# Normalising on ScalarE, with a bias from GpSimd and one more pipeline round, in the two mixing feed-forwards

### Which function is being tuned?

```python
def _layernorm(x, axis=-1, eps=1e-05):
    m = jnp.mean(x, axis=axis, keepdims=True)
    v = jnp.var(x, axis=axis, keepdims=True)
    return (x - m) / jnp.sqrt(v + eps)

def _L0_ffn_ref(x, W_r, W_k, W_v, mu_r, mu_k):
    x_prev = jnp.concatenate([jnp.zeros((B, 1, C), x.dtype), x[:, :-1, :]], axis=1)
    xr = mu_r * x + (1.0 - mu_r) * x_prev
    xk = mu_k * x + (1.0 - mu_k) * x_prev
    r = jax.nn.sigmoid(jnp.einsum('btc,dc->btd', xr, W_r))
    k = jnp.einsum('btc,dc->btd', xk, W_k)
    k_act = jnp.square(jax.nn.relu(k))
    return r * jnp.einsum('btc,dc->btd', k_act, W_v)

x = L0_attn_x                                   # (16, 512, 128) float32
x = x + 0.5 * _L0_ffn_ref(_layernorm(x), ...)
x = x + _L0_attn_ref(_layernorm(x), ...)
x = x + 0.5 * _L0_ffn_ref(_layernorm(x), ...)
...                                             # nine more sublayers of layers 1 to 3
```

### What was edited?

ScalarE computes the normalised values as x times rstd plus a bias, and GpSimd makes that bias, minus mean times rstd, in two operations of 128x4 elements. VectorE no longer normalises. The normalisation has lag 1 on ScalarE and stands last in its list; the transposition and the copy have lag 2, mix, products and activations lag 3, value product and addition lag 4, each one more than before. Ahead of its statistics VectorE waits until all sequences up to the one two before are normalised.

```diff
--- before.py
+++ after.py
@@ -259,7 +259,8 @@
     ph = Phase(nc, f"mix{k.phase}")
     norm = Norm(ph, k, x, pad=1)
     s = ph.signals("pad_zeroed difference_made mixed gate_done key_done gate_ready key_relued key_ready "
-                   "value_done gated added")
+                   "value_done gated added shift_steps shift_made")
+    shift = ph.sb("shift", [P, 2, BLK])
     diff = ph.sb("diff", [P, T])
     xr = [ph.sb(f"xr{j}", [P, T]) for j in range(2)]
     xk = [ph.sb(f"xk{j}", [P, T]) for j in range(2)]
@@ -302,11 +303,19 @@
                 xs = x[:, bass.ds(i * BLK, BLK), :]
                 nc.vector.tensor_tensor(xs, xs, gated[:], ALU.add).then_inc(s.added, 1)
 
-            pipelined(dve, k.seqs, [(0, on(dve, norm.dve_statistics)), (2, mix), (3, add), (0, on(dve, norm.dve_normalise))])
+            def statistics(i, par):
+                at_least(dve, norm.s.normalised, (i - 1) * BLK)
+                norm.dve_statistics(dve, i, par)
+            pipelined(dve, k.seqs, [(0, statistics), (3, mix), (4, add)])
 
         @block.gpsimd
         def _(pool):
-            pipelined(pool, k.seqs, [(0, on(pool, norm.pool))])
+            def shifts(i, par):
+                pool.wait_ge(norm.s.rstd_made, i + 1)
+                nc.gpsimd.tensor_tensor(shift[:, par, :], norm.mv[:, par, :, 0], norm.rstd[:, par, :], ALU.mult).then_inc(s.shift_steps, 1)
+                pool.wait_ge(s.shift_steps, i + 1)
+                nc.gpsimd.tensor_tensor(shift[:, par, :], k.zero[:].broadcast_to([P, BLK]), shift[:, par, :], ALU.subtract).then_inc(s.shift_made, 1)
+            pipelined(pool, k.seqs, [(0, on(pool, norm.pool)), (0, shifts)])
 
         @block.tensor
         def _(pe):
@@ -327,7 +336,7 @@
                 for b in range(BLK):
                     last = nc.tensor.matmul(ps_value[:, b, :], key[par][:, b * P:(b + 1) * P], wv, start=True, stop=True)
                 last.then_inc(s.value_done, 1)
-            pipelined(pe, k.seqs, [(3, value), (1, on(pe, norm.pe)), (2, products)])
+            pipelined(pe, k.seqs, [(4, value), (2, on(pe, norm.pe)), (3, products)])
 
         @block.scalar
         def _(act):
@@ -343,7 +352,13 @@
 
                 at_least(act, s.gated, (i - 1))
                 nc.scalar.activation(gate[par][:], ps_gate[:], ACT.Sigmoid).then_inc(s.gate_ready, 1)
-            pipelined(act, k.seqs, [(1, on(act, norm.act)), (2, activate)])
+            def normalise(i, par):
+                act.wait_ge(s.shift_made, i + 1)
+                at_least(act, norm.s.transposed, i - 1)
+                for b in range(BLK):
+                    nc.scalar.activation(norm.n[par][:, b:b + 1, :], x[:, bass.ds(i * BLK + b, 1), :], ACT.Identity,
+                                         bias=shift[:, par, b:b + 1], scale=norm.rstd[:, par, b:b + 1]).then_inc(norm.s.normalised, 1)
+            pipelined(act, k.seqs, [(2, on(act, norm.act)), (3, activate), (1, normalise)])
     ph.close()
```

### What does the profiler show before the change?

One profiled execution on the slowest core, in us unless ns is written; L12 is line 12 of the kernel. 1 busy time (PEld: TensorE's weight loads), 2 busy tenths in 40 slices (PEclk: granted clock), 3 DMA queues, 4 the chain that ended last, 5 costly groups with the idle time before them and its releaser, 6 DMA issues. The chain is left out here.

```text
span 5669.4 us, 107261 instructions
## 1 busy us (share of the span) xinstructions
PE 4429.9 (78%) x37817; PEld 2768.4 (49%) x37817; DVE 3847.6 (68%) x10079; ACT 2403.2 (42%) x4553; POOL 1815.3 (32%) x2360
## 2 busy tenths in 40 slices
PE   4699999688860876666956588998565999788998
PEld 3122222366430874445735334444344777566776
DVE  6688888576967435886778577775785555575553
ACT  3488887410530124440022266666222444223443
POOL 2455554211437001331144344442443110361110
PEclk9699999988985567667977699999777999888999
DMA  1222221000341543100000133231000000000001
GB/s 43 51 50 47 51 54 37 6 2 9 133 150 42 156 102 77 33 22 11 1 0 0 30 61 56 58 62 28 0 0 20 1 0 1 1 1 1 0 0 31
DMA packets 211004, 202.65 MB, mean 36 GB/s; under 512 B 26115, under 2 KB 188543, under 8 KB 209967
## 3 DMA queue, kind: packets, MB, share of 16 engines
q1 hardware_dynamic: 210607, 197.46, 14.8%
HBM read 119.15 MB, written 72.88 MB: 34 GB/s over the span
## 5 line engine op out<-in xcount | busy, mean ns | idle before, releaser
L542 DVE TENSOR_REDUCE rotary_maxima<-rotary_ps_s 128x1 f32<-128x512 f32 x1024 | 643.7, 682 | 116.7 <-PE rotary_ps_s L708 114.8
L783 ACT ACTIVATE rotary_probs<-rotary_ps_s 128x512 f32<-128x512 f32 x1024 | 552.5, 596 | 126.2 <-PE rotary_ps_s L722 123.7
L2210 DVE SCALAR_TENSOR_TENSOR x<-moe_ps_out,moe_weights,x 128x128 f32 (+1 forms) x1024 | 285.5, 344 | 457.6 <-PE moe_ps_out L2251 430.0
L539 DVE CUSTOM_DVE_ANT_0 alibi_masked<-alibi_ps_s,alibi_added_mask 128x128 f32<-128x128 f32 (+3 forms) x1024 | 450.0, 487 | 197.0 <-PE alibi_ps_s L708 191.1
L2251 PEld LDWEIGHTS moe_ps_out<-w_moe_w,moe_hidden 128*128 128x128 f32 x4096 | 495.0, 192 | 108.2 <-issue 80.4
L2251 PE MATMUL moe_ps_out<-w_moe_w,moe_hidden 128*128 128x128 f32 x4096 | 500.6, 275 | 0.0
L2300 ACT ACTIVATE moe_hidden<-moe_ps_hidden,w_moe_b 128x512 f32<-128x512 f32 x512 | 345.5, 687 | 360.0 <-PE moe_ps_hidden L2238 348.2
L2238 PE MATMUL moe_ps_hidden<-moe_z,w_moe_w 128*128 128x512 f32 x1024 | 488.2, 599 | 0.0
L783 ACT ACTIVATE alibi_probs<-alibi_ps_s 128x512 f32<-128x512 f32 (+3 forms) x1024 | 394.3, 440 | 190.8 <-PE alibi_ps_s L730 185.7
L217 POOL TENSOR_TENSOR moe_rstd<-moe_meanvar,eps 128x4 f32<-128x4 f32 x64 | 12.8, 200 | 906.2 <-DVE moe_meanvar L190 906.2
L708 PE MATMUL rotary_ps_s<-rotary_k_stack,rotary_q_stack 64*128 64x512 bf16 x1024 | 250.1, 403 | 51.9 <-DMA rotary_k_stack<-rotary_parts 27.0
(11 more groups left out here) (488 smaller groups left out, 10135.6 us busy)
## 6 DMA issues: line engine op xcount, KB each, us to landing
rotary_parts<-rotary_part SPq DMA_DIRECT2D x96, 128.0 KB, 2.2
rotary_q_stack<-rotary_parts SPq DMA_DIRECT2D x192, 64.0 KB
rotary_k_stack<-rotary_parts SPq DMA_DIRECT2D x192, 64.0 KB
convolve_bands<-in_filters SPq DMA_DIRECT2D x192, 64.0 KB, 2.6
alibi_parts<-alibi_part SPq DMA_DIRECT2D x96, 128.0 KB, 2.3
alibi_q_stack<-alibi_parts SPq DMA_DIRECT2D x192, 64.0 KB
alibi_k_stack<-alibi_parts SPq DMA_DIRECT2D x192, 64.0 KB
delta_kq<-convolved SPq DMA_DIRECT2D x16, 512.0 KB, 3.6
```

What stands on the lines that cost most here:

```text
L539: v.tensor_tensor_reduce(masked[u % 4][:, 0:keys_of(blk)], scores, added_mask[:, T - keys_of(blk):], 1.0, -3e38, ALU.add, ALU.max, to).the ...
L542: v.tensor_reduce(to, scores, AXIS.X, ALU.max).then_inc(s.max_made, 1)
L783: nc.scalar.activation(probs[u % 8][:, 0:T - lo], ps_s2[(j - 2 + u) % 3][:, 0:T - lo], ACT.Exp).then_inc(s.exp_made, 1)
L2210: v.scalar_tensor_tensor(xb, ps_out[e % 2][:, b:b + 1, :], weights[par][:, b, e:e + 1], xb, ALU.mult, ALU.add).then_inc(s.added, 1)
```

### How long did it take before?

| what | value |
|---|---|
| time before, median of 3 runs | 5683.07 us (5675.04 to 5703.88) |
| the profiled execution's own time | 5671.16 us |
| its span | 5669.4 us |
| granted TensorE clock, mean | 0.852 |
| VectorE busy, 60 to 116 us, within the first mixing phase | 53.08 of 56.00 us |
| TensorE matmuls busy, same stretch | 36.23 us |
| ScalarE busy, same stretch | 22.82 us |
| GpSimd busy, same stretch | 15.51 us |

### What happened to the run time?

The kernel now needs 1.8% more time.

The changed kernel takes 5781.86 us (median of 4 runs, 5770.74 to 5804.14), against 5679.06 us for the kernel before in the same comparison. The ratio is 1.0177, with a 95% interval of 1.0134 to 1.0221: 1.8% slower. Run again later, it was 1.0164 times the kernel before (1.0141 to 1.0187).

What follows compares the result with a forecast made beforehand. VectorE bounds the mixing stages at 5.87 us a round; a chain of waits makes it 8.1, 2.3 us more in about 12 rounds, 27 us a stage, plus 3 minus 2 at the ends: two stages about 57 us, 5740 us, range 5718 to 5768.

Steps and rivals of the forecast that it cites:

- What bounds the kernel: First mixing stage: VectorE sets the pace, 5.87 us a round, 1.11 us of it normalising; ScalarE idles 2.01 us before its relu.
- The ring: Mixing stages: statistics, mix, key matmul, activations and normalising wait on each other without overlap, 2.3 us more a round.
- The turn of the ring at full clock: One mixing round: 3.48 us statistics to mix, 2.91 us key matmul to sigmoid, 1.65 us normalising, about 0.1 us handing over: 8.1 us.
- The clock: Mixing stages: if less busy TensorE loses its clock, matmuls add up to 1 us a round, filling the upper range.
- The ends of the phases: Each mixing stage: the extra round at the end costs some 3 us, a faster start gives back about 2.
- The sum: Two mixing stages together: about 57 us more, to 5740 us, range 5718 to 5768; slower 0.89.
- The way to the other side: Mixing stages: normalisations ready before statistics ask, VectorE stays the limit, 1.11 us less in 32 rounds, about 5648 us; faster 0.03.

### Why was the prediction right in its mechanism and too low in its size?

**What bounds the kernel: right.** I said that VectorE sets the pace of the mixing phases, 5.87 us a round, and that ScalarE has room. (Rounds of 5.69 and 5.87 us alternate, 5.8 us on average.) Where VectorE's statistics no longer had to wait for the end of ScalarE's round, because VectorE waited for GpSimd's bias instead or because ScalarE normalised first in its round, the round fell to 4.98 and 4.76 us and the kernel to 0.9946 and 0.9934 times the kernel before. The relief of VectorE is real, and the change as made does not get it.

**The ring: right, and the main cause of the measured outcome.** I said that VectorE's wait for the normalised sequences, together with the place of the normalising at the end of ScalarE's round, strings statistics, mix, key product, activations and normalising into one chain, a ring that turns once a round. The changed kernel's VectorE waits 44.7 us for ScalarE's normalising in ten rounds, and a round takes 9.33 us against 5.8 us before. With that one wait altered, and every engine's work, lag and order left alone, 1.0177 times the kernel before became 0.9946 times; with the wait left and ScalarE normalising first, 0.9934 times. Both mixing phases together are 92.6 us longer in the changed kernel's trace.

**The turn of the ring at full clock: right.** The sum was 3.48 us of statistics and mix, 2.91 us from key product to sigmoid, 1.65 us of normalising and 0.1 us of handing over, 8.1 us. With TensorE kept busy by extra products whose result nobody reads, so that its clock was 1.00, the ring turned in 8.13 us. The four normalisations took 1.64 us in it, as in the later phase that they were read from. The Trainium skill, "ScalarE: Activation LUTs", section "What ACT_TABLE_LOAD costs", gives an activation with a per-partition bias 280 ns and 0.833 ns an element, 93 ns more for a second such operand and 93 ns of overlap between neighbours; for 128 elements that is an estimate of 480 ns for one and 1.64 us for four, and the changed kernel's trace agrees (482 ns and 1.64 us).

**The clock: this step failed.** I wrote that if TensorE lost its clock, the matmuls in the ring would "add up to 1 us a round; that fills the upper range". I took the full clock as the likeliest case, and the 5740 us hold nothing for a lower one. In both traces of the change the clock fell: it was 0.73 and 0.71 in the ring, a mean of stretches at its two levels, 1.2 and 2.4 GHz (0.50 from 40.9 to 47.0 us, 1.00 from 50 to 53 us), and the key product, 1.13 us before, took mostly 2.08 us. The same numbers of matmuls were spread over 9.3 us instead of 5.8 us, with a pause of 2.8 us on average in each round before the key product. The loss stands inside the ring, so all of it counts: 9.33 against 8.13 us, 1.2 us a round, and 28 us in both phases by the traces of the run with the extra products and of the change on the same chip. As the extra products hold up the first two turns of each phase by some 2.3 us, the clock's own cost is about 33 us by estimate. The clock was not a cause of its own. With the ring opened by the altered wait it was 1.00 (from 55 to 90 us), and with the ring closed but TensorE given more to do it was 1.00 too (from 50 to 131 us). The Trainium skill, "TensorE: Matmul & The Clock Gate", section "What's actually happening", says that the low clock is the default and that activity releases it. By that rule the ring, which makes TensorE wait, lowers the clock, and the lower clock lengthens the ring; the traces agree, with 0.73 in the ring and 1.00 in these two stretches, in which TensorE had more to do in the same time.

**The ends of the phases: too small.** I counted 12 rounds at 2.3 us more, 3 us for the extra round at the end and 2 us back from a faster start, 28 us a phase. With the extra products, and the clock at 1.00 from the third turn of the ring on, the first phase is 32.3 us longer (98.1 to 130.4). The start gave back 3.8 us, more than I said. The end cost 5.4 us. The first turn of the ring took 10.4 us and the second 8.75 us, not 8.1: ScalarE's table load for the sigmoid, 1.28 us, falls into the chain of the first, and the extra products hold up the key product by 1.3 and 1.1 us. Both phases: 65 us by the traces, about 60 us by estimate without what the products cost themselves, against 57 predicted.

**The sum.** 65 us with TensorE kept busy and 28 us between that and the change (by estimate 60 us of ring at full clock and 33 us of low clock) make the 93 us by which the mixing phases grew; measured for the whole kernel were 103 us first and 84 us in the repetition. The prediction had 57 us and an upper end of 5768 us. The first measurement was 14 us above it, since the clock alone was to fill the range; the repetition's 84 us would have been just inside. The missing term is the clock's; with 93 us in the mixing phases, the scatter of the rest decides on which side of the range's end the time falls.

**The way to the other side: it did not happen here, and it is right as a mechanism.** It said that with the normalisations ready in time VectorE stays the limit and the kernel takes about 5648 us, 35.5 us less. With ScalarE normalising first that is what happens: VectorE is busy for 93% of the time from 43.8 to 86.7 us, and the kernel takes 5627.73 us, 40 us below the kernel before on that chip, of which the traces find 28 us in the mixing phases.

**What stays open.** Between the two profiled executions the span grew by 19 us more than the mixing phases account for, mostly in the attention and the feed-forward that follow them. I take that for scatter. All that lies outside the two mixing phases took 5492.4 us in one profiled execution of the change and 5465.8 us in another, 26.6 us apart with the same kernel; before it was 5473.1 us, and in the four other runs 5455.6 to 5476.5 us. In parts: with code that is the same there, the time from the attention's first statistics to the second mixing phase's was 922.6 us before, 930.3 us and 919.4 us in two runs of the change, and 916.6 us and 924.7 us in the two with extra products; from the first statistics of the feed-forward to those of the next phase it was 241.1 us before, 248.4 and 236.5 us in the two runs of the change. No experiment was aimed at it. The range of four executions of one kernel, up to 33 us here, is of the same size. Open is also why the end of a phase cost 5.4 us and not 3.

### What carries over to other kernels?

Before moving work to an idle engine, walk from each wait on that engine's result back through what the engine does ahead of it in its own list. If the walk comes back to the waiting engine one round earlier, the round is the sum of the chain and the relief is lost; waiting for the buffer's true last reader, or putting the moved work first in its engine's round, opened it here. And where such a chain holds matmuls and leaves TensorE pauses, price them at the lower clock too, from rows, and give that case weight: here the chain lowered the clock that it depends on, to 0.73, and that cost 1.2 us a round.

### What did the runs show of the hardware?

Extra products whose result nobody reads made the kernel faster, 5744.11 us against 5762.18 us on the same chip: ten products a round (20 matmul records in the trace), 2.4 us of TensorE's time in its longest pause, raised the granted clock in the ring from 0.71 to 1.00 and took each mixing phase from about 144.6 to about 130.6 us.

The matmuls' busy share does not tell the two clocks apart: 57.09 of 93.30 us, 61%, at 0.73 in the ring, and 40.95 of 65.00 us, 63%, at 1.00 in the kernel before. At the low clock each matmul is longer, so the share looks kept up. Per microsecond the ring held 2.4 matmul records and the kernel before 3.9.

GpSimd's operations on 128x4 elements are not of one length, and a busy VectorE alone does not decide it. In the first mixing phase of the changed kernel 27 of the 32 steps that make the bias took 0.20 us, most of them while VectorE ran the gating product; the 5 that took 0.45 us all began while it ran the mix for the key product. With the altered wait, 14 of the 32 took 0.6 to 0.7 us, 12 of them beside VectorE's difference. Why is not shown.
